# One core: a tile's row maxima, differences and exponentials as one instruction each over both heads' PSUM banks, with a new order on every engine

## The diff under test

The two banks of scores become one tile of two banks, and so do the differences and the exponentials. Maxima, differences and exponentials of a tile are one instruction each, where they were two; the eight transposes between them are one call behind one semaphore. The lists of calls of all engines have a new order. ScalarE's list has a second reload of the exponential tables in a step, as one exponential now stands between two of the Gelu calls.

```diff
--- before
+++ after
...
-    below = [sb(f"below{g}", [P, PAIRS, P]) for g in range(2)]
-    probs = [sb(f"probs{g}", [P, PAIRS, P]) for g in range(2)]
+    below = sb("below", [P, 2, PAIRS, P])
+    probs = sb("probs", [P, 2, PAIRS, P])
...
-    p_s = [pb(f"p_s{g}", [P, PAIRS, P]) for g in range(2)]
+    p_s = pb("p_s", [P, 2, PAIRS, P])
...
-    s_done, max_done, sub_done, s_turned = sems("s_done", 2), sems("max_done", 2), sems("sub_done", 2), sems("s_turned", 2)
-    p_ready, pv_done = sems("p_ready", 2), sems("pv_done", 2)
+    s_done, max_done, sub_done, s_turned = sem("s_done"), sem("max_done"), sem("sub_done"), sem("s_turned")
+    p_ready, pv_done = sem("p_ready"), sems("pv_done", 2)
...
-        def exp(b, r, g):
-            if not there(b):
-                return
-            after_tile(act, s_turned[g], b, r)
-            after_tile(act, pv_done[g], b, r - 1)
-            nc.scalar.activation(probs[g][:, :, :].rearrange("p j c -> p (j c)"),
-                                 p_s[g][:, :, :].rearrange("p j c -> p (j c)"), ACT.Exp, scale=QK_SCALE).then_inc(p_ready[g], 1)
+        def exp(b, r):
+            if not there(b):
+                return
+            after_tile(act, s_turned, b, r)
+            after_tile(act, pv_done[0], b, r - 1)
+            after_tile(act, pv_done[1], b, r - 1)
+            nc.scalar.activation(probs[:, :, :, :].rearrange("p g j c -> p (g j c)"),
+                                 p_s[:, :, :, :].rearrange("p g j c -> p (g j c)"), ACT.Exp, scale=QK_SCALE).then_inc(p_ready, 1)
...
-            after_tile(dve, s_done[0], b, r - 1)
-            after_tile(dve, s_done[1], b, r - 1)
+            after_tile(dve, s_done, b, r - 1)
             nc.vector.tensor_copy(qT[:, :, :].rearrange("p j c -> p (j c)"), p_t[:, :]).then_inc(qT_ready, 1)
-        def maxima(b, r, g):
-            if not there(b):
-                return
-            after_tile(dve, s_done[g], b, r)
-            nc.vector.tensor_reduce(mx[:, g, :], p_s[g][:, :, :], AX.X, ALU.max).then_inc(max_done[g], 1)
-        def subtract(b, r, g):
-            if not there(b):
-                return
-            after_tile(dve, max_done[g], b, r)
-            after_tile(dve, s_turned[g], b, r - 1)
-            nc.vector.tensor_tensor(below[g][:, :, :], p_s[g][:, :, :], mx[:, g, :].unsqueeze(2).to_broadcast([P, PAIRS, P]),
-                                    ALU.subtract).then_inc(sub_done[g], 1)
+        def maxima(b, r):
+            if not there(b):
+                return
+            after_tile(dve, s_done, b, r)
+            nc.vector.tensor_reduce(mx[:, :, :], p_s[:, :, :, :], AX.X, ALU.max).then_inc(max_done, 1)
+        def subtract(b, r):
+            if not there(b):
+                return
+            after_tile(dve, max_done, b, r)
+            after_tile(dve, s_turned, b, r - 1)
+            nc.vector.tensor_tensor(below[:, :, :, :], p_s[:, :, :, :], mx[:, :, :].unsqueeze(3).to_broadcast([P, 2, PAIRS, P]),
+                                    ALU.subtract).then_inc(sub_done, 1)
...
-            wait(pe, p_ready[0], tile)
-            wait(pe, p_ready[1], tile)
+            wait(pe, p_ready, tile)
             for win in range(2):
                 for g in range(2):
                     rows, own = slice(DH * g, DH * (g + 1)), slice(WIN * win, WIN * (win + 1))
-                    nc.tensor.matmul(p_s[g][own, :, :], w["ident_b"][rows, rows],
+                    nc.tensor.matmul(p_s[own, g, :, :], w["ident_b"][rows, rows],
                                      w["q_mask"][rows, min(r + win, 1), :].unsqueeze(1).to_broadcast([DH, PAIRS, P]),
                                      start=True, stop=False, skip_group_check=True)
             for j in range(PAIRS):
...
                     for g in range(2):
                         rows, own = slice(DH * g, DH * (g + 1)), slice(WIN * win, WIN * (win + 1))
                         at = P * r + WIN * win
-                        last = nc.tensor.matmul(p_s[g][own, j, :], qT[rows, j, own], kT[rows, j, at:at + P],
+                        last = nc.tensor.matmul(p_s[own, g, j, :], qT[rows, j, own], kT[rows, j, at:at + P],
                                                 start=False, stop=True, skip_group_check=True)
-                        if j == PAIRS - 1 and win == 1:
-                            last.then_inc(s_done[g], 1)
-        def turn_scores(b, r, g):
-            if not there(b):
-                return
-            after_tile(pe, sub_done[g], b, r)
-            for j in range(PAIRS):
-                last = nc.tensor.transpose(p_s[g][:, j, :], below[g][:, j, :], w["ident"][:, :])
-            last.then_inc(s_turned[g], 1)
+            last.then_inc(s_done, 1)
+        def turn_scores(b, r):
+            if not there(b):
+                return
+            after_tile(pe, sub_done, b, r)
+            for g in range(2):
+                for j in range(PAIRS):
+                    last = nc.tensor.transpose(p_s[:, g, j, :], below[:, g, j, :], w["ident"][:, :])
+            last.then_inc(s_turned, 1)
         def weigh(b, r, g):
             if not there(b):
                 return
             pe.wait_ge(v_mixed[r], (32 if r < TILES - 1 else 16) * (b + 1))
-            after_tile(pe, p_ready[g], b, r)
+            after_tile(pe, p_ready, b, r)
             for j in range(PAIRS):
                 for win, v in ((0, v_mix), (1, v_own)):
                     own = slice(WIN * win, WIN * (win + 1))
-                    last = nc.tensor.matmul(p_oh[g][own, j, :], probs[g][:, j, own], v[:, r, 2 * j + g, :],
+                    last = nc.tensor.matmul(p_oh[g][own, j, :], probs[:, g, j, own], v[:, r, 2 * j + g, :],
...
```

More of the change, by code:

```diff
@@ L749, in step @@
             add_turns(s - 1, 2)
-            rest_of_o(s - 2, 2)
             rest_of_o(s - 2, 3)
@@ L755, in step @@
             add_turns(s - 1, 3)
+            inverse_norms(s - 1, 3)
             inverse_deviation(s - 2)
-            inverse_norms(s - 1, 3)
             normalise(s - 1, 3)
@@ L761, in step @@
             normalise(s, 0)
+            rest_of_o(s - 1, 0)
+            rest_of_o(s - 1, 1)
+            rest_of_gated(s - 2, 0)
             add_turns(s, 1)
-            rest_of_gated(s - 2, 0)
-            rest_of_o(s - 1, 0)
+            rest_of_o(s - 1, 2)
             rest_of_gated(s - 2, 1)
-            rest_of_o(s - 1, 1)
             rest_of_gated(s - 2, 2)
@@ L886, in step @@
         def step(s, layer):
-            log_norms(s - 1, 1)
-            copy_o(s - 2, 2)
+            square(s - 1, 2, 0)
+            first_norms(s - 1, 1)
             copy_v(s - 1, 3)
-            first_norms(s - 1, 1)
             copy_o(s - 2, 3)
[L892 to L895, removed]
+            round_o(s - 2, 3)
+            exp(s - 1, 0)
             copy_k(s - 1, 1)
@@ L898, in step @@
             first_norms(s - 1, 2)
-            round_o(s - 2, 3)
+            square(s - 1, 3, 1)
             square(s - 1, 3, 0)
@@ L902, in step @@
             copy_o(s - 1, 0)
-            exp(s - 1, 1, 0)
-            exp(s - 1, 1, 1)
+            round_o(s - 1, 0)
             copy_h2(s - 2)
+            log_norms(s - 1, 3)
             square(s, 0, 0)
+            first_norms(s - 1, 3)
             copy_k(s - 1, 2)
-            round_o(s - 1, 0)
+            exp(s - 1, 1)
             square(s, 0, 1)
-            log_norms(s - 1, 3)
             copy_v(s, 0)
-            first_norms(s - 1, 3)
             layernorm(s - 2)
-            copy_o(s - 1, 1)
[L915 to L920, removed]
+            copy_v(s, 1)
+            exp(s - 1, 2)
+            copy_k(s - 1, 3)
+            round_hn(s - 2)
+            square(s, 1, 1)
+            copy_o(s - 1, 1)
             log_norms(s, 0)
-            square(s, 1, 0)
             first_norms(s, 0)
             gelu(s - 2, layer, 0)
-            square(s, 2, 1)
+            square(s, 1, 0)
+            round_o(s - 1, 1)
             gelu(s - 2, layer, 1)
             round_gated(s - 2, 0)
-            round_o(s - 1, 1)
-            square(s, 2, 0)
+            act.preload_act_table_set(EXP_TABLES)
+            exp(s - 1, 3)
             copy_v(s, 2)
+            copy_o(s - 1, 2)
+            copy_k(s, 0)
+            round_o(s - 1, 2)
+            square(s, 2, 1)
+            gelu(s - 2, layer, 2)
             round_gated(s - 2, 1)
-            copy_k(s, 0)
-            gelu(s - 2, layer, 2)
             act.preload_act_table_set(EXP_TABLES)
-            exp(s - 1, 3, 0)
-            exp(s - 1, 3, 1)
+            log_norms(s, 1)
             round_gated(s - 2, 2)
@@ L1070, in step @@
         def step(s, layer):
+            rotate(s - 1, 3, layer, 1)
+            rotate(s - 1, 3, layer, 0)
+            sum_squares(s - 1, 3)
             add_to_x(s - 2, layer)
-            sum_squares(s - 1, 3)
+            maxima(s - 1, 1)
+            clip(s - 1, 3)
+            subtract(s - 1, 1)
+            statistics(s - 2)
             copy_q(s - 1, 2)
-            statistics(s - 2)
-            clip(s - 1, 3)
```

(167 more changed lines are left out.)

## The computation

```python
x = L0_attn_u                                    # (16, 512, 128)
xn = _layernorm(x, axis=-1)
x = x + _L0_attn_ref(xn, ...) + _L0_ffn_ref(xn, ...)

def _layer(x, ...):                              # twice; 8 heads of 64, windows of 64 tokens
    h = shift_token(x)
    q, k, v = split(h @ wqkv)                    # each to heads
    q, k = l2norm(q) * qs, l2norm(k) * ksc
    q, k = rotary_xpos(q, k)
    # each window of queries sees its own window of keys and the one before
    sim = einsum('bhwid,bhwjd->bhwij', bq * 8.0, bk)
    sim = where(mask, -finfo.max, sim)
    attn = softmax(sim, axis=-1)
    o = einsum('bhwij,bhwjd->bhwid', attn, bv)
    x = x + o @ wo
    h = layernorm(shift_token(x)) * lg + lb
    a, g = split(h @ w1 + b1)
    return x + (a * gelu(g)) @ w2 + b2
```

## The kernel as it stood

| | before |
|---|---|
| time, median of 3 runs | 1406.68 us (1405.17 to 1410.39) |
| time of the profiled execution | 1410.54 us |
| its span on the core | 1408.7 us |
| TensorE matmul, busy | 1304.8 us (93%) |
| TensorE weight load, busy | 1051.3 us (75%) |
| VectorE, busy | 1289.0 us (92%) |
| ScalarE, busy | 948.6 us (67%) |
| GpSimd, busy | 1080.2 us (77%) |
| chain that ended last | TensorE 74%, VectorE 9%, issue 5% |

### Its profile

The page is one execution under the profiler, slowest core; times in us unless marked ns, Lnnn a source line. Parts: engine busy times, 40 slices in busy tenths (PEclk is TensorE's granted clock), DMA queues, the critical chain, the costliest instruction groups (busy, mean ns, idle before and its releaser), DMA issues.

```text
span 1408.7 us, 41846 instructions
## 1 busy us (share of the span) xinstructions
PE 1304.8 (93%) x14296; PEld 1051.3 (75%) x14296; DVE 1289.0 (92%) x2594; ACT 948.6 (67%) x1902; POOL 1080.2 (77%) x1212
## 2 busy tenths in 40 slices
PE   4656899999999999999999999999999999999984
PEld 2435678888888788888888887888888888878863
DVE  7774899999999999999999999999999999999972
ACT  5573576677676776776676767777766766777752
POOL 3374788888888888888888888888888888888861
PEclk9786999999999999999999999999999999999997
DMA  5412111111101111010111011111111111111100
GB/s 167 119 40 60 27 25 21 27 26 22 23 22 26 26 26 26 19 26 19 26 27 24 21 28 43 41 41 40 35 34 41 41 30 26 41 41 41 41 16 23
DMA packets 158418, 50.91 MB, mean 36 GB/s; under 512 B 122803, under 2 KB 157598, under 8 KB 158366
## 3 DMA queue, kind: packets, MB, share of 16 engines
q1 hardware_dynamic: 149918, 46.03, 13.9%
q10 hardware_dynamic: 8448, 4.20, 1.0%
HBM read 12.46 MB, written 8.39 MB: 15 GB/s over the span
## 4 chain that ended last, share of the span: by engine, by line
PE 74%; DVE 9%; issue 5%; ACT 2%; POOL 1%; DVEq 0%; POOLq 0%; ACTq 0%
PE p_s L1212 7%; PE p_s L1202 6%; PE p_o L1223 5%; PE p_t L1229 4%; PE p_t L1164 4%; PE p_k L1223 4%; PE p_k L1173 3%; DVE rot L951 3%; PE p_s L1194 3%; PE p_key L1142 2%; PE p_q L1142 2%; PE p_q L1229 2%; PE p_v L1142 2%; PE p_v L1143 2%; PE p_v L1144 2%
## 5 line engine op out<-in xcount | busy, mean ns | idle before, releaser
L700 POOL TENSOR_TENSOR qk_n<-rot 128x1024 f32<-128x1024 f32 x128 | 305.7, 2388 | 9.6 <-DVE rot L951 9.0
L709 POOL TENSOR_TENSOR qk_n<-qk_n,rn 128x1024 f32<-128x1024 f32 x128 | 243.8, 1905 | 10.1
L717 POOL TENSOR_TENSOR oT_lo<-oT,oT_hi 128x512 fp32r<-128x512 f32 x128 | 164.2, 1283 | 10.8 <-ACT oT_hi L827 10.7
L982 DVE TENSOR_REDUCE mx<-p_s 128x4 f32<-128x512 f32 x256 | 171.7, 681 | 0.5
L989 DVE TENSOR_TENSOR below<-p_s,mx 128x512 f32<-128x512 f32 x256 | 169.1, 681 | 1.2
L812 ACT ACTIVATE probs<-p_s 128x512 f32<-128x512 f32 x256 | 145.9, 596 | 30.6 <-PE p_s L1212 23.8
L951 DVE TENSOR_TENSOR rot<-p_q,turns 128x1024 f32<-128x1024 f32 x128 | 154.7, 1208 | 5.3 <-ACT sq L788 4.5
L951 DVE TENSOR_TENSOR rot<-p_key,turns 128x1024 f32<-128x1024 f32 x128 | 155.4, 1214 | 1.4 <-POOL qk_n L700 1.3
L961 DVE TENSOR_REDUCE ss<-sq 128x16 f32<-128x1024 f32 x128 | 155.0, 1211 | 1.0
L1212 PE MATMUL p_s<-ident,below 128*128 128x128 f32 x1024 | 148.9, 273 | 5.1 <-DVE below L989 4.2
L820 ACT COPY oT<-p_t 128x512 f32<-128x512 f32 x128 | 74.4, 581 | 103.4 <-PE p_t L1229 103.4
(11 more groups left out here) (186 smaller groups left out, 3903.4 us busy)
## 6 DMA issues: line engine op xcount, KB each, us to landing
v_mix<-v_own SPq DMA_DIRECT2D x224, 128.0 KB, 2.7
u<-in_u SPq DMA_DIRECT2D x16, 256.0 KB, 3.0
first_sums<-u ACTq DMA_DIRECT2D x16, 256.0 KB, 2.3
acc<-first_sums SPq DMA_DIRECT2D x16, 256.0 KB, 3.0
out<-acc SPq DMA_DIRECT2D x16, 256.0 KB, 2.7
wqkv_raw<-in_wqkv SPq DMA_DIRECT2D x2, 768.0 KB
w_raw<-in_w SPq DMA_DIRECT2D x2, 341.0 KB
wo_raw<-in_wo SPq DMA_DIRECT2D x2, 256.0 KB
```

What stands on the lines that cost most here:

```text
L700: nc.gpsimd.tensor_tensor(qk_n[:, r % 2].rearrange("p a (h d) -> p a h d", h=2), rot[:, 0].rearrange("p a (h d) -> p a h d", h=2), rot_swa ...
L709: nc.gpsimd.tensor_tensor(qk_n[:, r % 2], qk_n[:, r % 2], rn[:, r % 2].unsqueeze(2).to_broadcast([P, 2 * HEADS, DH]), ALU.mult).then_inc(q ...
L717: nc.gpsimd.tensor_tensor(oT_lo[:, :, at], oT[:, r % 2], oT_hi[:, :, at].bitcast(F32), ALU.subtract).then_inc(o_lo_ready, 1)
L982: nc.vector.tensor_reduce(mx[:, g, :], p_s[g][:, :, :], AX.X, ALU.max).then_inc(max_done[g], 1)
```

## Forecast, written ahead of the run

The prediction took TensorE to bound the layer steps, with VectorE close behind. From 1406.7 us it took 8 for TensorE's idle time and added 5 for switches, about 1404; it predicted 1,403 us, range 1,382 to 1,425.

## Timing with the edit

The edit cost 6.3% of the run time.

The kernel after takes 1496.40 us, the median of 4 runs (1495.53 to 1502.90), beside 1407.49 us for the kernel before: a ratio of 1.0627, with a 95% interval of 1.0600 to 1.0654. That is 89 us more, and it lies outside the range that was given.

A forecast was written before the change was run, and what follows sets the result against it.

The forecast's parts named there:

- The step that failed: ScalarE in the layer steps: one more pair of table loads per step, put aside as ScalarE is busy only 143 of 200 us.
- TensorE bounds the layer steps: Layer steps, 700 to 900 us: TensorE busy 197.48 of 200 us, the chain of waits almost wholly through its matmuls.
- VectorE saves 0.15 us for each merged pair, 39 us: Maxima and differences on VectorE: one instruction of 1,211 ns for two totalling 1,362, saved 256 times, 1.2 us per step.
- VectorE's slack gives TensorE half of its idle time, 8 us: TensorE idles 16 us over some 1,250 us of layer steps; time freed on VectorE might give back 8 us.
- One more switch of TensorE in a step, 5 us: TensorE's matmul order: 13 switches per step instead of 12, each about 0.17 us, so 5 us lost over 32 steps.
- The strongest way to the other side: Merged score-to-exponential chain without overlap of heads, later means on VectorE: 0.6 us stall per step, 19 us, giving 1,423 us.

## Review

### Why the prediction was wrong

**The main cause.** The new order moves the last exponential of a step between the second and the third Gelu call of ScalarE, and so puts a reload of the exponential tables there and another pair of loads around the third Gelu. With all table loads taken out and everything else of the change kept, the kernel took 1446.2 us in place of 1496.4: the loads are 50 us of the loss of 89. Taking out the second pair alone gave 1475.8 us, so 21 us belong to it and 30 to the pair that the step has anyhow, with its reload at the new place. With the reload at its old place, behind the third Gelu, that pair cost nothing that can be measured: the old kernel without loads took 1407.3 us. Of the other 39 us, the merging is about 8 and the new order by itself 31.

**How the loads reach TensorE.** In the trace of the kernel after, the reload (1.28 us) and the exponential (1.02 us) stand ahead of ScalarE's copy of the third tile's values, which frees the bank that the third Gelu's matmuls write; TensorE waits 0.96 us for it in each step. The wait falls away when the pair does. Of the pair it is the reload that delays: behind the load ahead of the first Gelu, ScalarE idled for TensorE in every step between 300 and 1,300 us. The second pair delays the third Gelu and the rounding next to the last reload. In the chain of waits GpSimd's list follows that rounding, and the output projection follows GpSimd's list; TensorE's waits for GpSimd (7.4 and 5.1 us between 300 and 1,300 us) are gone without the second pair. That these waits are the 21 us is argued from the traces; no run moved them alone.

**The step that failed.** The prediction put the loads aside with the words that ScalarE is "busy only 143 of 200 us" and that none of this is on the bounding engine. The loads and their new places thus entered its sum at nothing, where they cost 50 us. The share was right, and it is 143 of 200 us after the change as well. It is an average over a step: from 821 to 833 us, in the kernel after, ScalarE has hardly a gap, and what stands behind a load in its list comes later by it. Two loads added to the old order between the second and the third Gelu cost 72 us, which shows the same without the rest of the change; TensorE then waited 0.9 us in a step for the third Gelu and 0.6 for the copy of the third tile's values.

**TensorE bounds the layer steps.** True of the kernel before (197.5 of 200 us busy). It didn't hold after the change: TensorE idles 11.3 of 200 us, and the chain of waits lies on it for 42% of the span in place of 74%.

**VectorE saves 0.15 us for each merged pair, 39 us.** This was mis-sized too. A merged maximum took 1,222 ns for two of 681, a merged difference 1,217, as the prediction had it. But two in a row overlap: two differences took 1.28 us from the start of the first to the end of the second, against 1.22 merged. By the starts of the next instructions, a pair in a row costs 1.20 us and a merged one 1.14, so an estimate from the traces is 0.06 us each, 16 us for all 256. Nor did VectorE's busy time fall: 1289.0 us before, 1288.8 after. And the step from there to a gain failed. It was taken that VectorE's slack gives TensorE half of its idle time, 8 us; with the loads out and the new order kept, undoing the merging made the kernel about 8 us faster (1438.6 against 1446.2 us).

**One more switch of TensorE in a step, 5 us.** The prediction priced the new order by its switches between narrow matmuls (scores and weighing) and those of full width. This term was mis-sized. With the heads apart and no loads, the new order still takes 1438.6 us against 1407.3 for the old one under the same conditions: the order by itself costs 31 us. TensorE is as busy there as before, 98.7% against 98.6% from 300 to 900 us, so most of the lost time lies inside what counts as busy. The number of switches was off: TensorE's calls change 14 times in a step between the two kinds in the new order, and 10 or 12 times, by layer, in the old one. That is three more, not one.

The starts of TensorE's matmuls in the two traces without loads split the loss. Here every gap between two starts is set against the shortest gaps of its kind, the kind being the matmuls on either side. More gaps of the costly kinds make a step 0.4 us longer, some 13 us in 32 steps; gaps longer than the shortest of their kind, that is waits, make it 0.7 us longer, some 21 us. So the waits for other engines, which the prediction didn't price here, are the larger part. The split is an estimate from the traces. One wait that is new stands out, that of the key projection's weight load for VectorE's rotation (300 to 1,300 us), in the new order with heads apart and no loads:

```profile
PEld p_key L1142 <- DVE rot L951: 17.4, 26, 0.7
```

and in the kernel before:

```profile
PEld p_key L1142 <- DVE rot L951: 0.7, 3, 0.2
```

No run changed the order of TensorE alone, so which of its places cost how much stays open.

**The strongest way to the other side.** It was named as the merged chain of scores, maximum, difference, transposes and exponential, with a stall of 0.6 us in a step and 19 us in all. The stall was there: with the loads out, the scores of the next tile wait 0.5 us in a step for the merged exponential, and hardly at all with the heads apart. But the merging costs only about 8 us in the new order, by two measurements, with loads (1496.4 against 1488.6 us, a single run) and without; with the heads apart, TensorE waits for VectorE's rotation instead. In the old order, with each merged call at the place of the second head's, it costs 68 us (1476.4 us). So the mechanism is real, and the new order takes most of it away; what that order paid for it was not seen.

The costs don't add. In the old order the merging and a second pair of loads cost 68 and 72 us, each alone; in the new order, 8 and 21.

**What a load lasts.** Every load in these traces lasts 1,283 ns. Where the activation behind it waits for nothing else, it starts 0.01 to 0.02 us after the load's end, as at 823.17 and 827.97 us in the kernel after. The Trainium skill, page "ScalarE: Activation LUTs", section "What ACT_TABLE_LOAD costs", gives about 1,283 ns for the load, which the trace bears out, and about 1,380 ns of drain with it, 2.66 us for every switch; no such drain shows in this trace, where 1.31 us pass between the end of the instruction before the load and the start of the one behind it (821.86 to 823.17 us). The same page, in its section on table sets, says that cheap functions such as identity are in every set; the runs agree, since with Identity in place of Gelu no load was left in the steps.

### What to carry to other kernels

A busy share says little about an engine that works through a list in order: look at the stretch in which an addition lands, at the gaps there, and at what stands behind it in the list and who waits for that. A table switch on ScalarE should stand where nothing urgent follows; here the same pair of loads was free with its reload behind the last Gelu, and cost 30 us with it ahead of a copy that TensorE needed. Fewer and larger instructions on an engine that isn't the bound lengthened the chain through it, and what an order does to make room for that has to be priced too. What a merged instruction saves is read from the starts of two in a row, not from the sum of their lengths.

### What the runs showed that had not been expected

In the old kernel, one pair of table loads in a step, 2.57 us of ScalarE's time and 82 us over 32 steps, costs nothing that can be measured (without it, the ratio is 0.9983, 0.9967 to 1.0000), and a second pair almost its whole length: 72 of 82 us. And TensorE can be equally busy, 98.6% and 98.7%, in two orders of the same matmuls that differ by 31 us, since, by the estimate above, switches and short waits between its matmuls count as busy time.
